# Attention and mixture-of-experts on one core: score rows in both halves of the partitions, units of both passes together, and a longer TensorE program per head

## The chip, the core and the metric

The kernel runs on one core of a Trainium2 chip. A core has five engines that work side by side and meet only at semaphores: TensorE (PE; it multiplies, with weight loads shown apart as PEld), VectorE (DVE), ScalarE (ACT), GpSimd (POOL) and SyncE (SP, which here only issues transfers). The metric is the device time of one execution in microseconds, lower is better.

TensorE's array can be used in parts: a product with 32 output rows takes a column tile of 32, and four such products, each for another quarter of the output partitions, can be under way at a time. A product over more than 64 partitions of its operands takes all 128 rows of the array; one over at most 64 can take a row half.

## The reference

Input x is 4 sequences of 1024 tokens with 128 channels. After a layer norm come 16-head attention (8 channels a head) with relative positions on queries, keys and values, clipped at a distance of 31, and a mixture of 64 experts (6 a token, at most 64 tokens each) beside a shared one. Cut to the attention:

```python
q, k, v = (qkv[0] * scale, qkv[1], qkv[2])
attn = jnp.einsum('bhid,bhjd->bhij', q, k)
qL = jnp.einsum('bhid,hdm->bhim', q, rpe_k_table)
attn = attn + jnp.take_along_axis(qL, idx, axis=-1)
kL = jnp.einsum('bhjd,hdm->bhjm', k * scale, rpe_q_table)
attn = attn + jnp.swapaxes(jnp.take_along_axis(kL, idx, axis=-1), 2, 3)
attn = jax.nn.softmax(attn, axis=-1)
out = jnp.einsum('bhij,bhjd->bhid', attn, v)
...
out = out + jnp.einsum('inbh,hnd->bhid', S, rpe_v_table)
...
x = x + _L0_attn_ref(xn, ...) + _L0_ffn_ref(xn, ...)
```

## The kernel before

A head is one of the 64 pairs of sequence and attention head. Its scores are computed transposed: keys on the partitions, queries in the columns. They are cut into 16 **units**: unit u is the block of 128 keys J = u // 2 against the 512 queries of half u % 2, one PSUM bank. Each head goes through its units twice. **Pass 1** writes banks 0 and 1, and VectorE reads each (L1408, `tops`) for the maxima over keys. **Pass 2** computes the same scores again, less the maximum, into banks 2 and 3, and ScalarE takes the exponential into `PT` (L1096).

The scores are products of split bf16 numbers: 48 rows of `Qs` and `Ks` hold the parts of queries and keys, further rows the maximum in three parts (ROW_M, zeros in pass 1) and the position terms for far distances, at partitions 64 to 78. So a product runs over 73 or 79 partitions and takes all rows of the array. A unit has four column tiles of 32 keys, each in one or two pieces (far below and far above the diagonal). Near the diagonal, within one tile of 32, the position terms come from a window: `WT` holds them in three bf16 parts at partitions 0 to 95, and a product with a stacked identity `eye3` adds 96 columns of them.

The program is written out head by head, from iteration h = -4 to 65, with no loop. Iteration h has 16 **slots** s. Slot s holds unit s of pass 1 of head h + 1, and unit s - 6 of pass 2 of head h (in slots 0 to 5 units 10 to 15 of head h - 1). In odd slots stand the `values` products (PT times `Vst`, four column tiles at 128 rows). Besides: the transposition of the maxima (slot 1, L914), the distance terms (slot 5: transposing `dq_s`, L944, and `tab` times `Ks`), the transposition of results (slot 9, L932), the next head's `dq` (slot 11), the relative values (slot 13, `WP` times `TOE`, 96 in the trace) and `ysel` (slot 15). Each unit waits for the read of the unit two before it in its pass; a wait that stands alone ahead of a product rides on it, and of several all but one become instructions of their own.

`pause(count)` puts semaphore increments on `paced`, for which nobody waits, into TensorE's program. In slots 12 to 15 they fill an iteration up to BLOCK = 1024 instructions; PER_HEAD = 1007 is the count of the others, a weight load and a product being two. For h from 0 to 65 that is 17 pauses (8 or 7 in four iterations that do routing work). The start has 58 and iterations -4 to -2 have 54 each in slot 11.

SyncE issues the transfers of an iteration in a fixed order: `dq_s`, the maxima into `Qs` (needed by pass 2 from slot 6), queries and tables of head h + 4, the windows of head h + 2, keys of head h + 4, then `aj_d` and `dq_d`. After iteration 29 stands the stage of the 64 experts, and after iteration 63 the tail with the output projection.

## Time and profile before

| | us |
|---|---|
| median of 3 runs | 1529.62 (1525.92 to 1534.31) |
| span of the profiled execution | 1522.0 |
| TensorE busy | 1325.6 (87%) |
| VectorE busy | 1111.2 (73%) |
| ScalarE busy | 797.9 (52%) |
| GpSimd busy | 541.3 (36%) |
| mean granted TensorE clock | 0.937 of full |

The profile is of one execution. Its span runs from the first to the last instruction of the program; the timed runs are 7.6 us above it at their median. Register, branch, semaphore and DMA-issuing instructions are not counted as busy. TensorE's clock is granted in two levels, 1.00 being 2.4 GHz and 0.50 being 1.2 GHz. The end of a product is modelled, so the distance from one start to the next is a better measure of what it costs than its duration.

### The profile page before, as it was taken

Reading aid. Unit: us, or ns where it says so; the run is one execution under the profiler, and the core shown is the slowest. Engines: PE = TensorE matmul, PEld = TensorE weight load, DVE = VectorE, ACT = ScalarE, POOL = GpSimd, SP = SyncE. Lnnn points to the kernel's source line nnn. Section 1 sums busy time; section 2 is a strip of 40 time slices with the busy share of each in tenths; the row PEclk is TensorE's granted clock in tenths of the full one; section 3 lists DMA queues with packets and bytes.
Section 4 is the critical chain, followed back from the end, with each engine's and each line's share of the span. In section 5 each row is a group of like instructions: output and inputs, shape, how many; then the busy total and the mean of one; then the engine's idle time right before and its main releaser. Section 6 shows DMA issues by size and latency. Waiting matters only on the chain. (4 is left out here: it accounts for less than half of the span.)

```text
span 1522.0 us, 75140 instructions
## 1 busy us (share of the span) xinstructions
PE 1325.6 (87%) x32698; PEld 895.9 (59%) x32698; DVE 1111.2 (73%) x2461; ACT 797.9 (52%) x1408; POOL 541.3 (36%) x552
## 2 busy tenths in 40 slices
PE   2785399999999999988989899999999999999887
PEld 1352256666666666655668565666666666666555
DVE  7684378888888888887764676777777767777762
ACT  1332135655665666655541455665666555656544
POOL 3453212222222222222434244444444444444423
PEclk9897559999999999999995799999999999999999
DMA  4444546666556555554564566666666666666532
GB/s 97 138 142 138 159 158 200 200 207 193 186 183 191 190 176 183 181 184 153 174 189 145 160 183 182 183 192 198 186 183 196 183 176 180 190 183 183 149 104 58
DMA packets 167209, 260.10 MB, mean 171 GB/s; under 512 B 33980, under 2 KB 89397, under 8 KB 166886
## 3 DMA queue, kind: packets, MB, share of 16 engines
q1 hardware_dynamic: 155414, 248.46, 52.5%
q0 software_dynamic: 11472, 6.83, 3.7%
q8 instruction: 264, 4.33, 1.1%
q14 instruction: 59, 0.48, 0.1%
HBM read 145.14 MB, written 112.37 MB: 169 GB/s over the span
## 5 line engine op out<-in xcount | busy, mean ns | idle before, releaser
L1408 DVE TRANSPOSE_TENSOR_REDUCE tops<-PS 128x16 f32<-128x512 f32 x1024 | 689.7, 699 | 190.1 <-PE PS L697 183.9
L1096 ACT ACTIVATE PT<-PS 128x512 f32<-128x512 f32 x1024 | 590.2, 596 | 423.4 <-PE PS L697 416.1
L697 PE MATMUL PS<-Qs,Ks 73*32 73x512 bf16 (+29 forms) x11904 | 666.4, 322 | 66.8 <-DVE tops L1408 45.6
L697 PEld LDWEIGHTS PS<-Qs,Ks 73*32 73x32 bf16 (+1 forms) x11904 | 308.9, 97 | 266.7 <-DVE tops L1408 94.0
L697 PE MATMUL PS<-PT,Vst 128*9 128x256 f32 (+7 forms) x7552 | 345.4, 286 | 12.6 <-issue 12.1
L638 POOL COPY WP<-PT 128x768 f32<-128x768 f32 x128 | 105.3, 822 | 645.4 <-ACT PT L1096 460.9
L697 PE MATMUL PS<-WT,eye 96*32 96x96 bf16 (+2 forms) x4352 | 294.7, 206 | 0.2 <-issue 0.2
L697 PEld LDWEIGHTS PS<-PT,Vst 128*9 128x9 f32 x7552 | 187.8, 91 | 82.6 <-issue 32.3
L697 PEld LDWEIGHTS PS<-WT,eye 96*32 96x32 bf16 x4352 | 186.8, 99 | 22.5 <-issue 1.2
L657 POOL TENSOR_TENSOR ajp<-dq_s,ajp 128x508 bf16<-128x508 f32 x128 | 147.3, 1151 | 10.4
L626 POOL DMA_INDIRECT acc_d<-XNA,tok_i x64 | 100.8, 1575 | 78.8 <-DMA acc_d<-XNA,tok_i 66.2
L1120 ACT ACTIVATE ajp<-PS 128x508 bf16<-128x508 f32 x128 | 76.8, 600 | 95.4 <-PE PS L697 95.4
L655 POOL CAST ajp<-dq_s 128x508 bf16<-128x508 f32 x128 | 78.7, 615 | 125.2 <-DVE dq_s L1449 125.2
L944 PE MATMUL PS<-ident,dq_s 127*128 127x127 f32 x512 | 86.5, 295 | 39.5 <-DMA dq_s<-dq_d 39.3
L697 PE MATMUL PS<-WP,TOE 128*32 128x32 f32 x6144 | 110.1, 197 | 5.4 <-issue 4.7
L697 PEld LDWEIGHTS PS<-WP,TOE 128*32 128x32 f32 x6144 | 103.8, 111 | 18.3 <-issue 17.4
L1449 DVE TENSOR_TENSOR dq_s<-PS,ajp 128x508 f32<-128x508 f32 x128 | 83.2, 650 | 27.9 <-ACT ajp L1120 27.9
L1115 ACT ACTIVATE dq_e<-PS 128x1024 f32<-128x1024 f32 x64 | 65.6, 1024 | 41.7 <-PE PS L697 41.7
L944 PEld LDWEIGHTS PS<-ident,dq_s 127*128 127x128 f32 x512 | 58.4, 151 | 46.9 <-issue 44.2
L1454 DVE TENSOR_TENSOR Ym<-PS,ymask 128x256 f32<-128x256 f32 x64 | 27.2, 425 | 75.6 <-PE PS L697 75.6
L697 PE MATMUL PS<-PT,WT 128*88 128x512 f32 (+2 forms) x128 | 56.0, 632 | 18.5 <-DVE Ym L1290 6.2
L697 PE MATMUL PS<-tab,Ks 79*128 79x127 bf16 x512 | 53.6, 231 | 0.0
(199 smaller groups left out, 1025.9 us busy)
## 6 DMA issues: line engine op xcount, KB each, us to landing
aj_d<-ajp SPq DMA_DIRECT2D x64, 768.0 KB
WT<-aj_d SPq DMA_DIRECT2D x192, 256.0 KB
dq_d<-dq_e SPq DMA_DIRECT2D x64, 512.0 KB, 5.3
dq_s<-dq_d SPq DMA_DIRECT2D x64, 512.0 KB, 3.9
TOE<-toe_d SPq DMA_DIRECT2D x33, 768.0 KB, 5.8
q_stack<-PT SPq DMA_DIRECT2D x24, 256.0 KB, 2.5
Qs<-q_stack SPq DMA_DIRECT2D x64, 96.0 KB
Ks<-k_stack SPq DMA_DIRECT2D x64, 96.0 KB
```

What stands on the lines that cost most here:

```text
L626: pool.indirect_dma_start(out=acc_d, out_offset=bass.IndirectOffsetOnAxis(ap=tok_i[:, 1 + half, n:n + 1], axis=0), in_=Y[:, n, :], in_offs ...
L638: pool.tensor_copy(WP[:, 4 * part:4 * part + 4, :], src).then_inc(win_in[part], 1)
L655: pool.tensor_copy(low[:, 0], r1).then_inc(aj_mid, 1)
L657: pool.tensor_tensor(low[:, 1], r1, low[:, 0], ALU.subtract).then_inc(aj_parts, 1)
L697: return pe.matmul(o, l, r, start=start, stop=stop, skip_group_check=True)
L944: pe.matmul(PS[:, bank, a * P:a * P + DIST], dq_s[0:DIST, J * P:(J + 1) * P], ident[0:DIST, 0:DIST], start=a == 0, stop=False, is_transpos ...
L1096: act.activation(PT[:, TILE + N * J + 512 * half:TILE + N * J + 512 * half + 512], PS[:, 2 + u % 2, :], ACT.Exp).then_inc(s2_read, 1)
L1115: act.activation(dq_e[:, :], MISC, ACT.Copy).then_inc(dq_copied, 1)
L1120: act.activation(ajp[:, 0, 4 * part:4 * part + 4, 0:DIST], PS[:, 6 + part, :].rearrange("p (a n) -> p a n", n=P)[:, :, 0:DIST], ACT.Copy). ...
L1408: dve.tensor_reduce(tops[:, (h + 1) % 2, s // 2, 16 * (s % 2):16 * (s % 2) + 16], PS[:, s % 2, :].rearrange("p (c i) -> p c i", i=TILE), A ...
L1449: dve.tensor_tensor(dst, src, ajp[:, 0, 4 * part:4 * part + 4, 0:DIST], ALU.subtract).then_inc(aj_copied, 1)
L1454: dve.tensor_tensor(Ym[:, :].rearrange("p (t a x) -> p a t x", t=NJ, x=4), PS[:, 6, 0:256].rearrange("p (a t x) -> p a t x", t=NJ, x=4), y ...
```

## The change

- **Rows.** The rows of the maximum and of the far terms move up to partitions 48 to 62, and the whole stack stands twice: at partitions 0 to 62 and at 64 to 126 (`HALF`). Queries stand in both; of the keys, blocks with even J stand in the lower half and those with odd J in the upper, so `Ks` has half the columns. A score product runs over 57 or 63 partitions and takes one row half of the array.
- **Units together.** In each slot the unit of pass 1 and that of pass 2 have J of opposite parity, thus different row halves. `units` issues them together: the first pieces of both, the second pieces of both, then the windows of both. The waits of both stand ahead of the first product.
- **Windows.** A window needs 96 rows, which don't fit in 64. Parts 0 and 1 are added by one product over 64 rows (`eye3`), part 2 by a second one over 64 rows (`eye64`), of which half are zeros: 136 window products per head in place of 68.
- **Transfers.** Per head 9 for queries and tables in place of 4, 6 for keys in place of 3, 8 for windows in place of 3, 6 for maxima in place of 3.
- **Instructions.** BLOCK goes from 1024 to 1280, PER_HEAD from 1007 to 1157. The 256 more are 136 for window products and their weight loads, 14 waits that stand alone, and 106 pauses: 123 per iteration in place of 17, some 31 behind each of the slots 12 to 15. The whole program has 8441 pauses, where it had 1449.
- **Small.** Key columns are reordered in the projection ahead of the heads, `eye64` is made there by two operations on VectorE, and the fill of `Ks` moves to GpSimd.

```diff
-ROW_M = 64
-ROW_L = 73
-ROW_K = 73
-ROWS = 79
-FAR = ROWS - ROW_M
+ROW_M = 48
+ROW_L = 57
+ROW_K = 57
+ROWS = 63
+HALF = 64
 LOW = DIST - 1
 DROW = 1024 + 128
 SLOTS = 16
-BLOCK = 1024
-PER_HEAD = 1007
-EXTRA = 9
+BLOCK = 1280
+PER_HEAD = 1157
+EXTRA = 10
...
-        Qs = sb("Qs", [ROWS, RING, N], BF16)
-        Ks = sb("Ks", [ROWS, RING, N], BF16)
-        tab = sb("tab", [ROWS, RING, 2, P], BF16)
-        WT = sb("WT", [P, 3, 2 * N])
+        Qs = sb("Qs", [P, RING, N], BF16)
+        Ks = sb("Ks", [P, RING, N // 2], BF16)
+        tab = sb("tab", [P, RING, 3, P], BF16)
+        WT = sb("WT", [P, 3 * 6 * N // 4])
...
+        eye64 = sb("eye64", [P, HALF], BF16)
...
-        QUERIES = 16 * 4
-        KEYS = 16 * 3
+        QUERIES = 16 * 9
+        KEYS = 16 * 6
+        WINDOWS = 16 * 8
+        MAXIMA = 16 * 6
...
-                sp.dma_start(Qs[0:48, r, :], q_stack[hh * HD:hh * HD + HD, :, tok].rearrange("d n t -> (d n) t")).then_inc(stack_in[r], 16)
-                sp.dma_start(tab[0:48, r, :, :],
-                             tab_stack[hh * HD:hh * HD + HD, :, :, :].rearrange("d n v p -> (d n) v p")).then_inc(stack_in[r], 16)
-                sp.dma_start(Qs[ROW_M:ROW_M + 3, r, :], zero_d).then_inc(stack_in[r], 16)
-                sp.dma_start(Qs[ROW_M + 6:ROW_M + 12, r, :], q_far[hh, :, tok]).then_inc(stack_in[r], 16)
+                for side in range(2):
+                    top_row = HALF * side
+                    sp.dma_start(Qs[top_row:top_row + 48, r, :],
+                                 q_stack[hh * HD:hh * HD + HD, :, tok].rearrange("d n t -> (d n) t")).then_inc(stack_in[r], 16)
+                    sp.dma_start(Qs[top_row + ROW_M:top_row + ROW_M + 3, r, :], zero_d).then_inc(stack_in[r], 16)
+                    sp.dma_start(Qs[top_row + ROW_M + 6:top_row + ROW_M + 12, r, :], q_far[hh, :, tok]).then_inc(stack_in[r], 16)
+                for v, row, m in ((0, 0, 0), (1, 0, 1), (1, HALF, 2)):
+                    sp.dma_start(tab[row:row + 48, r, m, :],
+                                 tab_stack[hh * HD:hh * HD + HD, :, v, :].rearrange("d n p -> (d n) p")).then_inc(stack_in[r], 16)
...
+            def load_windows(t):
+                for side in range(2):
+                    for row, planes, part, s in ((0, (0, 4), 0, 0), (TILE, (0, 4), 1, 0), (0, (4, 6), 2, 0), (TILE, (4, 6), 2, 2)):
+                        row += HALF * side
+                        sp.dma_start(WTb[row:row + TILE, t % 3, planes[0]:planes[1], :, :].rearrange("p s j n -> p s (j n)"),
+                                     shear(t % 2, part, side, s, planes[1] - planes[0])).then_inc(wt_in[t % 3], 16)
...
-                    for n in range(3):
-                        sp.dma_start(Qs[ROW_M + n:ROW_M + n + 1, h % RING, :].rearrange("p (c j) -> p c j", j=TILE),
-                                     mparts[:, n, :]).then_inc(mrow_in, 16)
+                    for side in range(2):
+                        for n in range(3):
+                            row = HALF * side + ROW_M + n
+                            sp.dma_start(Qs[row:row + 1, h % RING, :].rearrange("p (c j) -> p c j", j=TILE),
+                                         mparts[:, n, :]).then_inc(mrow_in, 16)
...
+            def near_columns(J, half):
+
+                own = []
+                for s in range(4):
+                    t = 4 * J + s
+                    w = span(max(TILE * (t - 1), 0), min(TILE * (t + 2), N), half)
+                    if w:
+                        own.append((s, w, w[0] - TILE * (t - 1)))
+                return own
+
+            def scores(h, bank, J, half, n):
+
+                ins, row, r = None, HALF * (J % 2), h % RING
+                for s, k, w in pieces(J, half)[n]:
+                    key = P * (J // 2) + TILE * s
+                    ins = mm(PS[TILE * s:TILE * s + TILE, bank, w[0] - 512 * half:w[1] - 512 * half],
+                             Ks[row:row + k, r, key:key + TILE], Qs[row:row + k, r, w[0]:w[1]], start=n == 0)
+                return ins
+
+            def bias(h, bank, J, half, low):
+
+                ins, row = None, HALF * (J % 2)
+                for s, w, a in near_columns(J, half):
+                    eye = eye64[row:row + HALF, TILE * (s // 2):TILE * (s // 2) + TILE] if low else eye3[row:row + HALF, :]
+                    ins = mm(PS[TILE * s:TILE * s + TILE, bank, w[0] - 512 * half:w[1] - 512 * half], eye,
+                             WTb[row:row + HALF, h % 3, 4 + s % 2 if low else s, J // 2, a:a + w[1] - w[0]], start=False)
+                return ins
+
+            def units(first, second):
+
+                last = {}
+                if first is not None:
+                    h, u = first
+                    if u == 0:
+                        pe.wait_ge(stack_in[h % RING], QUERIES * (h // RING + 1))
+                        pe.wait_ge(keys_in[h % RING], KEYS * (h // RING + 1))
+                        pe.wait_ge(wt_in[h % 3], WINDOWS * (h // 3 + 1))
+                    wait(pe, s1_read, SLOTS * h + u - 1)
+                if second is not None:
+                    h, u = second
+                    if u == 0:
+                        pe.wait_ge(mrow_in, MAXIMA * (h + 1))
+                    wait(pe, s2_read, SLOTS * h + u - 1)
+                both = [(k, h, 2 * k + u % 2, u // 2, u % 2) for k, (h, u) in enumerate((first or (0, -1), second or (0, -1))) if u >= 0]
                 for n in range(2):
-                    for own in pieces:
-                        if n < len(own):
-                            s, kind, w = own[n]
-                            k = ROWS if kind == "U" else ROW_L
-                            ins = mm(
-                               PS[TILE * s:TILE * s + TILE, bank, w[0] - 512 * half:w[1] - 512 * half],
-                               Ks[0:k, r, P * J + TILE * s:P * J + TILE * s + TILE],
-                               Qs[0:k, r, w[0]:w[1]], start=n == 0)
-                return bias(bank, half, J, r3) or ins
-
-            def unit(i, c, u, which):
-
-                h, r = c, c % RING
-                ready, read, bank = ((s1_ready, s1_read, 0), (s2_ready, s2_read, 2))[which]
-                if which == 0 and u == 0:
-                    pe.wait_ge(stack_in[r], QUERIES * (h // RING + 1))
-                    pe.wait_ge(keys_in[r], KEYS * (h // RING + 1))
-                    pe.wait_ge(wt_in[h % 3], 48 * (h // 3 + 1))
-                if which == 1 and u == 0:
-                    pe.wait_ge(mrow_in, 48 * (h + 1))
-                wait(pe, read, SLOTS * h + u - 1)
-                J, half = u // 2, u % 2
-                scores(bank + u % 2, half, J, r, h % 3).then_inc(ready, 1)
+                    for k, *unit in both:
+                        last[k] = scores(*unit, n) or last.get(k)
+                for low in range(2):
+                    for k, *unit in both:
+                        last[k] = bias(*unit, low) or last[k]
+                if first is not None:
+                    last[0].then_inc(s1_ready, 1)
+                if second is not None:
+                    last[1].then_inc(s2_ready, 1)
...
-                    if on(1):
-                        unit(i, c + 1, s, 0)
+                    behind = (h, s - LAG) if s >= LAG else (h - 1, s + SLOTS - LAG)
+                    units((h + 1, s) if on(1) else None, behind if 0 <= behind[0] < HEADS else None)
...
-                    if s >= LAG and on(0):
-                        unit(i, c, s - LAG, 1)
-                    if s < LAG and on(-1):
-                        unit(i, c - 1, s + SLOTS - LAG, 1)
...
```

TensorE's rows of slot 12 before (first the unit of pass 1, J = 6, then that of pass 2, J = 3, which meets the diagonal). The sizes are output rows by columns.

```order
L697 MATMUL PS<-Qs,Ks 32x512 x4
L697 MATMUL PS<-Qs,Ks 32x352
L697 MATMUL PS<-Qs,Ks 32x384
L697 MATMUL PS<-Qs,Ks 32x416
L697 MATMUL PS<-Qs,Ks 32x448
L697 MATMUL PS<-Qs,Ks 32x160
L697 MATMUL PS<-Qs,Ks 32x128
L697 MATMUL PS<-Qs,Ks 32x96
L697 MATMUL PS<-Qs,Ks 32x64
L697 MATMUL PS<-WT,eye3 32x96 x3
L697 MATMUL PS<-WT,eye3 32x64
```

And in the changed program, the first twelve rows of the same slot:

```order
L716 MATMUL PS<-Qs,Ks 32x512 x4
L716 MATMUL PS<-Qs,Ks 32x352
L716 MATMUL PS<-Qs,Ks 32x384
L716 MATMUL PS<-Qs,Ks 32x416
L716 MATMUL PS<-Qs,Ks 32x448
L716 MATMUL PS<-Qs,Ks 32x160
L716 MATMUL PS<-Qs,Ks 32x128
L716 MATMUL PS<-Qs,Ks 32x96
L716 MATMUL PS<-Qs,Ks 32x64
L716 MATMUL PS<-WT,eye3 32x96 x3
L716 MATMUL PS<-WT,eye3 32x64
L716 MATMUL PS<-WT,eye64 32x96 x3
```

The scores are the same in number and size, but the two units now use different row halves, and the window is added twice, by `eye3` and by `eye64`. Pauses and waits are not in these rows.

SyncE's rows of one iteration before, from the skewed read of `dq_s` to the store of `aj_d`:

```order
L483 DMA dq_s<-dq_d 128x1024
L488 DMA Qs<-mparts 1x32x32 x3
L452 DMA Qs<-q_stack 48x1024
L453 DMA tab<-tab_stack 48x256
L455 DMA Qs<-zero_d 3x1024
L456 DMA Qs<-q_far 6x1024
L498 DMA WT<-aj_d 32x4x1024 x3
L461 DMA Ks<-k_stack 48x1024
L463 DMA Ks<-k_far 3x1024 x2
L524 DMA aj_d<-ajp 128x3x1024
```

And changed, down to the third pair of windows:

```order
L502 DMA dq_s<-dq_d 128x1024
L509 DMA Qs<-mparts 1x32x32 x6
L457 DMA Qs<-q_stack 48x1024
L459 DMA Qs<-zero_d 3x1024
L460 DMA Qs<-q_far 6x1024
L457 DMA Qs<-q_stack 48x1024
L459 DMA Qs<-zero_d 3x1024
L460 DMA Qs<-q_far 6x1024
L462 DMA tab<-tab_stack 48x128 x3
L488 DMA WT<-aj_d 32x4x512 x2
L488 DMA WT<-aj_d 32x2x512 x2
L488 DMA WT<-aj_d 32x4x512 x2
```

The six maxima still stand ahead of the loads for later heads, and the loads behind them are smaller and more.

## Rows read from the trace of the kernel before

**Rows 1.** The page, busy time and share of the span of each engine.

```profile
PE 1325.6 (87%) x32698; PEld 895.9 (59%) x32698; DVE 1111.2 (73%) x2461; ACT 797.9 (52%) x1408; POOL 541.3 (36%) x552
```

**Rows 2.** L1404: count, ns min/median/max, first and last start; whole span, then 755 to 850.

```profile
L1404 DVE TENSOR_REDUCE top<-tops x64: 580/610/623, 198.4 to 1480.6; 128x32 f32<-128x256 f32 x64
...
L1404 DVE TENSOR_REDUCE top<-tops x2: 580/596/612, 762.6 to 846.6; 128x32 f32<-128x256 f32 x2
```

**Rows 3.** Busy time by stage: PE, PEld, DVE, ACT, POOL; clock, DMA share, GB/s.

```profile
199.00:779.00 580.00, 534.12 (x14621) 358.40 (x14618) 485.03 (x1082) 340.74 (x598) 160.10 (x186) 0.97 0.59 185
...
845.00:1480.00 635.00, 584.52 (x16336) 400.86 (x16332) 463.36 (x953) 372.00 (x653) 266.56 (x259) 0.98 0.63 180
```

**Rows 4.** Pauses (L702), columns as in rows 2: 0 to 20, 165 to 181, 426 to 432 us.

```profile
L702 PEldq EVENT_SEMAPHORE  x58: 51/51/51, 1.0 to 9.7; - x58
...
L702 PEldq EVENT_SEMAPHORE  x54: 51/51/51, 171.6 to 179.9; - x54
...
L702 PEldq EVENT_SEMAPHORE  x17: 51/51/51, 426.2 to 431.6; - x17
```

**Rows 5.** Timeline of TensorE at full clock: start, us, line, operation, tiles, shape, count.

```profile
413.70 0.44 PE L697 MATMUL PS<-Qs,Ks 73*32 73x512 bf16 x6
...
416.41 0.22 PE L697 MATMUL PS<-WT,eye 96*32 96x96 bf16 x4
416.45 0.61 PE L697 MATMUL PS<-PT,Vst 128*9 128x160 f32 x16
...
418.47 0.21 PE L697 MATMUL PS<-WT,eye 96*32 96x96 bf16 x4
418.61 0.65 PE L944 MATMUL PS<-ident,dq_s 127*128 127x127 f32 x4
...
420.53 0.41 PE L697 MATMUL PS<-Qs,Ks 79*32 79x352 bf16 x8
...
427.93 1.63 PE L697 MATMUL PS<-WP,TOE 128*32 128x32 f32 x95
```

**Rows 6.** Busy time around a drop of the clock, then a stretch at half; one timeline row.

```profile
685.00:689.00 4.00, 2.09 (x68) 1.81 (x60) 3.83 (x11) 1.96 (x4) 0.00 (x0) 1.00 0.46 144
689.00:692.00 3.00, 3.00 (x24) 2.51 (x28) 0.00 (x0) 1.46 (x3) 0.51 (x1) 0.52 0.28 72
210.00:231.00 21.00, 21.00 (x305) 12.93 (x301) 13.49 (x27) 9.59 (x16) 3.18 (x5) 0.50 0.45 156
...
690.11 1.05 PE L944 MATMUL PS<-ident,dq_s 127*128 127x127 f32 x4
```

**Rows 7.** Timeline of TensorE at half clock, the iteration after the experts.

```profile
847.22 0.39 PE L914 MATMUL PS<-ident,top 128*32 128x128 f32 x1 [0.93 <-DVE top L1404]
...
848.03 1.06 PE L697 MATMUL PS<-PT,Vst 128*9 128x128 f32 x16
848.88 0.64 PE L697 MATMUL PS<-Qs,Ks 79*32 79x96 bf16 x8
849.31 0.29 PE L697 MATMUL PS<-WT,eye 96*32 96x96 bf16 x4
849.39 1.49 PE L697 MATMUL PS<-Qs,Ks 79*32 79x512 bf16 x16
...
855.17 1.08 PE L944 MATMUL PS<-ident,dq_s 127*128 127x127 f32 x4 [1.49 <-DMA dq_s<-dq_d]
...
857.88 1.04 PE L697 MATMUL PS<-PT,Vst 128*9 128x192 f32 x16
```

**Rows 8.** SyncE's three issues for the maxima in the timeline; their time to landing.

```profile
416.77 1.79 SPq L488 DMA_DIRECT2D Qs<-mparts  x3
...
DMA to landing us min/median/max: 1.7/1.7/3.3
```

**Rows 9.** Groups of VectorE's instructions, 240 to 700 us: busy us, mean ns, idle before.

```profile
L1408 DVE TRANSPOSE_TENSOR_REDUCE tops<-PS 128x16 f32<-128x512 f32 x382 | 258.1, 699 | 43.0 <-PE PS L697 41.3
L1449 DVE TENSOR_TENSOR dq_s<-PS,ajp 128x508 f32<-128x508 f32 x48 | 31.1, 649 | 0.0
```

74 lines of the change are left out of this document (34 added, 40 removed).

## The prediction

> **What bounds the kernel now.** I read the page first. TensorE is busy 1325.6 of 1522.0 us and VectorE 1111.2; no other engine is above 52% [rows 1]. Then the stages. VectorE's `top` reduction (L1404) is done once per head: 64 times, from 198.4 to 1480.6 us, with one hole between 762.6 and 846.6, where the expert stage lies [rows 2]. The other 62 intervals take 1282.2 - 84.0 = 1198.2 us, 19.3 us each; the hole is 84.0 - 19.3 = 65 us more. So: 199 us ahead, 63 iterations at 19.3, 65 us of experts, 42 us of tail [rows 2]. In the iterations TensorE is busy 92% of the time (534.12 of 580, 584.52 of 635), VectorE 84% and 73% [rows 3]. TensorE sets the pace there, with VectorE right behind: 16 reads of score banks at 699 ns are 11.2 of VectorE's roughly 15 us per head [rows 3, 9].
>
> The row that matters most is on neither list of costs. `pause` on TensorE's sequencer is a semaphore increment, and the page does not count it as busy. 58 of them at the program's start run from 1.0 to 9.7 us, so 8.7/57 = 0.153 us each; 54 in a row begin at 171.6 and at 179.9 us, 8.3/53 = 0.157; and of the 17 in one iteration the first begins at 426.2 and the last at 431.6 [rows 4]. The listed duration of 51 ns is not the price: the distance from one start to the next is, and I take 0.151 us, since 1.0 and 9.7 are rounded and the distances inside a run lie between 0.149 and 0.157. Today 17 x 0.151 = 2.6 us of sequencer time per iteration lie mostly under queued products.
>
> **The change part by part.** *The pauses.* An iteration of TensorE goes from 1024 to 1280 instructions. 1280 - 1157 = 123 are pauses (10 or 11 fewer in four iterations that route), where 1024 - 1007 = 17 were. The other 150 are 68 more window products, each a weight load and a product (136), and 14 more waiting instructions. 123 x 0.151 = 18.6 us of sequencer time, all in slots 12 to 15 (31 each, 4.7 us), is almost the whole period of today (19.3). A sequencer that issues pauses issues no products, so this cannot be hidden: an iteration takes at least 18.6 us plus whatever the sequencer does besides. What TensorE has in its queue when a slot's pauses start does run under them. This is the largest term by far, and it has no doubtful price.
>
> *Slots 12 to 15, besides the pauses.* Today this stretch lasts 431.6 + 0.15 - 426.2 = 5.55 us [rows 4], of which 2.57 are pauses, so 3.0 for the rest. In it the 96 relative-value products alone take 1.47 us (427.93 to about 429.4) [rows 5]. Below: only these products, 1.5, if all other issue is quick. Above: 3.0, plus 1.5 if the relative-value products run at half clock. I take 3.5, since the products of slot 13 outnumber what a queue could hold while the rest is shorter. Sum of the stretch: 18.57 + 3.5 = 22.1 us.
>
> *The granted clock.* In a pause slot TensorE has about a microsecond of work in 4.7. In 685 to 689 us it was busy 2.09 of 4.00 us and the granted clock then fell to half (1.2 GHz) in 689 to 692, to come back after a stretch of full work [rows 6]. From 210 to 231 us it was busy all the time and stayed at half [rows 6]. So I expect half clock through the pause slots in each iteration, and a return somewhere in slots 0 to 12. I put the return after slot 5, since the stretch after which it came back at 692 holds the same full-width transpositions (L944) that stand in slot 5 [rows 6].
>
> *Slots 0 to 5, at half clock.* From the iteration after the experts, which ran at half clock [rows 7]: 512 columns of a unit take 848.88 to 849.31 = 0.43 us, its window products 0.08. Now the units of both passes go together, 4 products of one in the upper 64 rows beside 4 of the other in the lower, so a slot costs 0.43 once, where it cost 0.43 twice; but the window part is two products instead of one (0.16 for 0.08). 6 x 0.59 = 3.5 us. Three blocks of values at 848.03 to 848.88 = 0.85 us: 2.6. Transposing `dq_s` with the key products, 855.17 to 857.88: 2.7. L914: 0.4. Together 9.2 us, where the same slots took 857.88 - 846.6 = 11.3 us [rows 2, 7].
>
> *Slots 6 to 12, at full clock.* Today from 420.53 to the first pause at 426.2, 5.7 us [rows 4, 5]. The pairing would free TensorE there, 0.17 us a slot, but VectorE's seven reads (4.9 us) and two subtractions of 0.65 [rows 9] already fill it: no gain. 5.8.
>
> Period: 22.1 + 9.2 + 5.8 = 37.1 us.
>
> *Tiling switches.* Window products are followed by values, same 128-row shape, after 0.04 us (416.41, 416.45); a full-width transposition follows them after 0.14 (418.47, 418.61) [rows 5]. If a change of shape costs this 0.10 us, the new 64-row products add at least two changes to each odd slot, 16 x 0.10 = 1.6 us an iteration; some of it lies under waits for VectorE or under pauses. It is in my range and not in the sum: at most 63 x 1.6 = 100 us. The Trainium skill, TensorEngine Tiling (Array Packing), Key Properties, says that changing the tiling mode, though not the tile, drains TensorE. It gives no duration; a drain at each change is the case of the full 100 us, none is my sum, and the trace of before has no 64-row product to tell.
>
> *SyncE.* Its issues per head grow: maxima 3 to 6, queries 4 to 9, windows 3 to 8, keys 3 to 6, 16 more. Three issues for the maxima take 1.79 us, and the median time to landing is 1.7 us [rows 8]. Six take 3.6. They are issued from 416.77, some 3.1 us after slot 0's products (413.70) [rows 5, 8]; the sixth is issued 3.0 us after the first and lands at 3.1 + 3.0 + 1.7 = 7.8 us. Slot 6 of both passes now waits for it. At half clock slot 6 begins at 9.2 us, so it is hidden; at full clock (slots 0 to 5 in 420.53 - 413.70 = 6.8 us) it would be exposed by 1.0. The other 13 issues more, 8 us if they cost the same 0.6 each, lie under the pauses.
>
> *Around the loop.* Ahead of it a memset moves and two small reductions are added: zero. The tail holds three iterations with pauses (63, 64, 65), 3 x 106 x 0.151 = 48 us more, of which I take 46: 42 + 46 = 88 us.
>
> **Sum.** 199 + 63 x 37.1 + 65 + 88 = 2689 us of span. The median of the three timed runs is 7.6 us above the profiled span (1529.62 against 1522.0): 2697 us.
>
> **Rivals.** (a) *Half clock throughout.* Rows 6 speak for it (210 to 231), the quick return at 692 against. Slots 6 to 12 then scale as slots 0 to 5 did, 11.3 us for 6.8, to 9.6: period 40.9, 199 + 2577 + 65 + 90 + 8 = 2939 us. (b) *The clock returns at once*, or is never lost: slots 0 to 5 wait for the maxima, 7.8 us, then 5.8: period 35.7, 2249 + 360 = 2609 us. With only 1.5 besides the pauses, 33.7 and 2483 us. (c) *The 64-row products do not run side by side.* Then a slot costs 0.43 once more; 6 x 0.43 + 7 x 0.22 = 4.1 us and the switches 1.6: period 42.8, 199 + 2696 + 65 + 90 + 8 = 3058 us. Nothing in before shows two row halves at work at once; four column tiles do overlap (8 products in 0.43 us at 512 columns a tile). The Trainium skill, TensorE: Matmul & The Clock Gate, Part 3, states that row and column tiling compose; by that this case falls away, and I leave it little. (d) *Faster: the pauses are hidden.* It needs a price per pause of a quarter of what rows 4 show. Without the pauses' weight VectorE has 16.1 and 14.1 us of work a head and TensorE 17.8 (busy time of rows 3 over 30 and 33 heads) less 16 x 0.17, plus 1.6 for the switches, 16.7: period 16.7, and 199 + 1052 + 65 + 45 + 8 = 1369 us. The point from which it decides, with 3.5 us of other work in slots 12 to 15 and some 11.5 in slots 0 to 12 at full clock (5.7 + 5.8): 123 p + 15 = 19.3, p = 0.035 us. Rows 4 have 0.15 in a run with nothing else in the queue and inside the iterations alike, so I give it 0.02.
>
> **How the numbers follow.** The forecast's case, return within slots 0 to 12 (2600 to 2850): 0.60. (a) 0.18. (b) 0.13. (c) 0.06. (d) 0.02, and 0.01 for no difference. Leaving out (c), (d) and parts of (a) and (b) gives 2490 to 2900 us. A measurement of this kernel can tell 0.5% from no change; slower by more than that has 0.97.
>
> **What would show it.** In the changed trace: 123 increments per iteration at 0.151 us, some 8440 in all; a period of L1404 of 37 us; PEclk half in slots 12 to 15 and whole by slot 6; slots 0 to 5 in some 9 us; 8 products of both passes in 0.43 us of half clock; TensorE's idle time before products put down to issue, not to VectorE. Wrong I am if the distance between two pauses is under 0.1 us, if slots 0 to 12 take under 13 or over 19 us, or if slot 6 waits for the maxima longer than a microsecond.

## The result and the profile after

| | before | after |
|---|---|---|
| median | 1527.77 us (1520.97 to 1534.31) | 2959.86 us (2955.68 to 2961.57) |
| span of the profiled execution | 1522.0 | 2953.9 |
| TensorE busy | 1325.6 | 1526.1 |
| mean granted clock | 0.937 | 0.657 |
| interval between two `top` reductions | 19.3 | 40.9 |

After takes 1.940 times the time of before (95% interval 1.932 to 1.949). The forecast was 2697 us with a range of 2490 to 2900: the sign and the main term hold, the time is 263 us longer and outside the range.

The page's line of busy times, after, as [rows 1], and two lines of its chain and its groups:

```profile
PE 1526.1 (52%) x36988; PEld 969.6 (33%) x37050; DVE 1121.7 (38%) x2462; ACT 806.6 (27%) x1408; POOL 539.9 (18%) x552
...
issue 22%; PE 18%; DVE 4%; SPq 2%; ACT 1%; DMA 1%
...
L716 PE MATMUL PS<-Qs,Ks 57*32 57x512 bf16 (+29 forms) x11904 | 556.4, 418 | 1271.1 <-issue 1218.3
```

TensorE sits idle 1218 us ahead of score products and the profile names no releaser: in the main its sequencer has not come to them yet. The wait for the maxima hides in this number too. It stands in an instruction of its own ahead of slot 6, and the trace has that instruction for each of 63 heads, 2.2 us long at a mean and over 0.1 us in 61. The pauses and the reductions that mark the iterations, columns as in rows 2 and 4:

```profile
L721 PEldq EVENT_SEMAPHORE  x8441: 51/51/51, 1.0 to 2942.9; - x197
...
L1439 DVE TENSOR_REDUCE top<-tops x64: 580/603/607, 197.7 to 2849.7; 128x32 f32<-128x256 f32 x64
```

One iteration in the timeline of TensorE (1103 to 1145 us; start, us, what, and in brackets the idle time ahead of it), of which these rows stand for the places that the prediction names:

```profile
1103.35 0.63 PE L716 MATMUL PS<-Qs,Ks 57*32 57x512 bf16 x10 [2.98 <-issue]
...
1109.88 0.62 PE L716 MATMUL PS<-PT,Vst 128*9 128x192 f32 x16
1112.18 0.42 PE L716 MATMUL PS<-Qs,Ks 63*32 63x352 bf16 x14 [1.68 <-issue]
...
1112.76 0.20 PE L716 MATMUL PS<-WT,eye 64*32 64x32 bf16 x2
1112.93 0.62 PE L716 MATMUL PS<-PT,Vst 128*9 128x224 f32 x16
...
1118.61 0.41 PE L716 MATMUL PS<-Qs,Ks 63*32 63x512 bf16 x12
1118.86 0.25 PE L716 MATMUL PS<-WT,eye 64*32 64x96 bf16 x8
1123.52 0.63 PE L716 MATMUL PS<-Qs,Ks 63*32 63x224 bf16 x12 [4.41 <-issue]
1123.90 0.39 PE L716 MATMUL PS<-WT,eye 64*32 64x96 bf16 x10
1124.22 1.85 PE L716 MATMUL PS<-WP,TOE 128*32 128x32 f32 x93
...
1133.95 0.63 PE L716 MATMUL PS<-Qs,Ks 63*32 63x512 bf16 x9 [6.95 <-issue]
...
1144.51 0.63 PE L716 MATMUL PS<-Qs,Ks 57*32 57x512 bf16 x10 [2.99 <-issue]
```

Slot 0 begins at 1103.35, slot 6 at 1112.18, slot 12 at 1118.61, and slots 13, 14 and 15 each start behind a gap of pauses. Slot 6 waits for the maxima, though its row says "issue": the instruction that waits for them lasts from 1109.90 to 1112.12, and the last of the six lands at 1112.09. The gap ahead of slot 14, 6.95 us, is longer than the other two of 4.3 to 4.4. The pauses of that iteration show why:

```profile
L721 PEldq EVENT_SEMAPHORE  x31: 51/51/51, 1118.6 to 1123.3; - x31
...
L721 PEldq EVENT_SEMAPHORE  x1: 51/51/51, 1125.9 to 1125.9; - x1
...
L721 PEldq EVENT_SEMAPHORE  x30: 51/51/51, 1129.1 to 1133.6; - x30
...
L721 PEldq EVENT_SEMAPHORE  x31: 51/51/51, 1134.0 to 1138.7; - x31
```

31 pauses take 4.7 us as forecast. But behind the first pause of slot 13, at 1125.9, the next starts at 1129.1: 3.1 us more than the 0.15 between two pauses, in which the sequencer does nothing and nothing holds it by a semaphore. Nearly every iteration has such a hole, of 0.9 to 5 us and about 2.2 at a mean, so the one shown is longer than most. In the 59 iterations without routing or expert work, slots 12 to 15 (first pause to last) take 24.6 us at a mean, where this one takes 25.6, and slots 0 to 12 take 16.3, where this one takes 15.5. The stages, columns as in [rows 3]:

```profile
1103.00:1107.00 4.00, 3.65 (x103) 2.45 (x107) 2.66 (x9) 1.73 (x3) 0.00 (x0) 0.54 0.02 4
1107.00:1110.00 3.00, 2.89 (x76) 2.33 (x72) 2.95 (x6) 2.21 (x6) 0.00 (x0) 1.00 0.05 8
1112.00:1118.60 6.60, 4.92 (x162) 2.87 (x163) 5.67 (x12) 3.31 (x6) 3.47 (x4) 1.00 0.40 110
...
1123.00:1126.00 3.00, 2.48 (x124) 2.38 (x128) 0.72 (x1) 0.60 (x1) 0.00 (x0) 0.50 1.00 279
1126.00:1129.00 3.00, 1.00 (x22) 0.28 (x14) 0.42 (x1) 0.00 (x0) 0.82 (x1) 0.81 1.01 362
...
1134.00:1144.00 10.00, 3.23 (x65) 1.57 (x65) 2.72 (x5) 1.19 (x2) 0.00 (x0) 0.50 0.00 0
```

The clock is at half in the pause slots (0.50) and whole from some 1107 us on, earlier than I had put it. It doesn't stay whole in every iteration. In 28 of the 59 it falls to half again in slots 6 to 12, and these slots 0 to 12 take 17.1 us at a mean, the other 31 take 15.6. One that falls, behind a wait of 1.65 us ahead of slot 6 at 948.14:

```profile
942.60:949.60 7.00, 5.24 (x163) 3.91 (x150) 4.17 (x9) 4.27 (x9) 0.83 (x1) 0.98 0.11 32
949.60:956.00 6.40, 5.66 (x106) 2.53 (x107) 5.16 (x10) 2.79 (x5) 3.47 (x4) 0.50 0.47 126
```

In the hole of the iteration shown first the 16 DMA engines are full (1.01). The queue of TensorE's own instructions, q8, moves pieces of 16,384 bytes. They are 256 instructions each: the page counts 329 of them here and 264 before, and the 84,325 and 67,749 instructions of TensorE make 329.4 and 264.6 times 256. From 1123.0 to 1125.9 us none is under way, and then one (packets, MB, share of the window):

```profile
q8 instruction: 1, 0.02, 4.8%
```

It starts at 1126.0 by its record and takes 1.6 us; the next pause comes 1.5 us behind its end. The piece in use at that time had begun at 1123.5 and was used up at 1126.1. SyncE's six maxima, against three in 1.79 us in [rows 8]:

```profile
1106.71 4.22 SPq L509 DMA_DIRECT2D Qs<-mparts  x6
```

### The profile page after: what moved, and what is told of

It is laid out like the page before. It is cut to its first block and busy times, and to the rows that moved or that the text cites. A ratio compares the mean times of both kernels' runs of the same rounds, so it can differ in the third digit from the quotient of the medians.

```text
span 2953.9 us, 92679 instructions
## 1 busy us (share of the span) xinstructions
PE 1526.1 (52%) x36988; PEld 969.6 (33%) x37050; DVE 1121.7 (38%) x2462; ACT 806.6 (27%) x1408; POOL 539.9 (18%) x552
## 5 line engine op out<-in xcount | busy, mean ns | idle before, releaser
L1443 DVE TRANSPOSE_TENSOR_REDUCE tops<-PS 128x16 f32<-128x512 f32 x1024 | 704.2, 704 | 1536.9 <-PE PS L716 1533.9
L716 PE MATMUL PS<-Qs,Ks 57*32 57x512 bf16 (+29 forms) x11904 | 556.4, 418 | 1271.1 <-issue 1218.3
L716 PEld LDWEIGHTS PS<-Qs,Ks 57*32 57x32 bf16 (+1 forms) x11904 | 197.2, 100 | 1526.5 <-issue 1354.9
L716 PE MATMUL PS<-PT,Vst 128*9 128x256 f32 (+7 forms) x7552 | 454.2, 367 | 3.6 <-issue 3.6
L716 PEld LDWEIGHTS PS<-WT,eye 64*32 64x32 bf16 x8704 | 318.1, 121 | 65.4 <-issue 24.4
L716 PE MATMUL PS<-WT,eye 64*32 64x96 bf16 (+2 forms) x8704 | 328.5, 242 | 0.0
L716 PEld LDWEIGHTS PS<-PT,Vst 128*9 128x9 f32 x7552 | 201.4, 107 | 148.0 <-issue 65.6
L716 PE MATMUL PS<-WP,TOE 128*32 128x32 f32 x6144 | 123.4, 239 | 3.6 <-issue 3.6
L716 PEld LDWEIGHTS PS<-WP,TOE 128*32 128x32 f32 x6144 | 115.3, 156 | 11.9 <-issue 3.8
L716 PE MATMUL PS<-Ym,ysel 128*8 128x256 f32 x512 | 66.5, 613 | 8.8 <-issue 8.8
```

Of the source, the lines that this page charges most:

```text
L716: return pe.matmul(o, l, r, start=start, stop=stop, skip_group_check=True)
L1443: dve.tensor_reduce(tops[:, (h + 1) % 2, s // 2, 16 * (s % 2):16 * (s % 2) + 16], PS[:, s % 2, :].rearrange("p (c i) -> p c i", i=TILE), A ...
```

## Experiments

Two theories stood at first. **Pauses and supply**: nearly all of the loss is the price of the pauses, and most of the 263 us that the forecast missed is the hole, a wait for TensorE's next piece of instructions. **Transfers and coupling**: the changed transfers, the maxima above all, or the waits that two units now share, cost what was missed, and would cost it without pauses too. Each time stands beside before, which took 1514.4 to 1534.0 us over all its runs. Except for e6 each is one run, so differences under some 20 us are not read, and those just above it are weak.

### The hole: e1, e10

**e1**: after, with the program's first pauses raised by half a piece of 256 instructions, so that every later instruction lies elsewhere in its piece. Nothing else changes.

```diff
-START = 58
+START = 186
```

> The changed kernel with 128 more increments at the start of TensorE's program, which shifts everything behind them by 128 instructions and nothing else. Theory (late instructions): the hole of 3.1 us in the pauses behind slot 13 is a wait for the next 16 KB of program, which is asked for late; shifted by 128, no boundary of 256 instructions falls behind the burst of slot 13, the hole goes, and the kernel is 63 x 3.1 = 195 us shorter, about 2765 us. Rival (the place itself): the sequencer stalls there because the burst has to drain; then the hole stays and the time is within 10 us of 2960.

2776.94 us, 183 less than after. The pauses of slots 12 to 14 in one iteration:

```profile
L721 PEldq EVENT_SEMAPHORE  x31: 51/51/51, 1026.8 to 1031.4; - x31
...
L721 PEldq EVENT_SEMAPHORE  x14: 51/51/51, 1034.0 to 1036.0; - x14
...
L721 PEldq EVENT_SEMAPHORE  x18: 51/51/51, 1036.0 to 1038.6; - x18
```

Slot 13's pauses now follow one another from 1034.0 to 1038.6 without a hole, at the same work around them (the burst of 93 relative-value products, the DMA share 0.78 from 1031 to 1034). The stretch from slot 12's first pause to slot 15's last is 22.5 us, where after has 25.6. Over the whole trace I counted TensorE's instructions and took the distances of over 0.6 us from one start to the next that lie at one fixed place modulo 256: in after they are 62 with 135 us, in e1 one with 0.7. So it is the boundary of a piece that waits, and which code stands on it decides the price. The expectation's rival, that the burst has to drain there, is out: the burst is the same and the hole is gone.

The holes are 135 of the 183 us. The means of the 59 plain iterations have the rest: slots 12 to 15 fall from 24.6 to 22.5 us, and slots 0 to 12 from 16.3 to 15.4, though nothing in them was changed. There e1's clock falls again in 11 of 59 iterations and after's in 28, and each such iteration is 1.5 to 1.9 us longer. Why it does so in one and not in the next no run here shows.

**e10**: after with the three large transfers made light from the fourth head on.

```diff
+                    part_ = SPAN if h < 4 else SPAN // 8
...
+                        n_ = N // 2 if t < 3 else 64
...
```

> The changed kernel as it is, 1280 instructions and 123 pauses, with the same light transfers (aj_d, windows, TOE) from the fourth head on; results wrong for these heads. In the changed kernel the hole of 3.1 us behind slot 13 begins at 1126.1, and the transfer engines are full from 1123 to 1129. Theory (the fetch queues behind data): the hole shrinks to under 1 us, and the run is 130 to 195 us shorter than 2960. Rival (the burst of 256 instructions in 2.6 us is simply faster than an undisturbed fetch): the hole keeps 2 us or more, and the run is within 70 us of 2960.

2904.95 us, 55 less; the gaps at the boundary fall from 135 to 89 us. Full DMA engines are about a third of it. The traces have the parts of such a gap (medians over 61 gaps of after and 60 of e10). The packet with the next piece starts 2.5 us behind the first instruction of the piece in use in after, and 1.5 us in e10. It takes 1.0 us in both, and the first instruction of the new piece starts 1.4 us behind its end in both. That is 4.9 and 3.9 us, and the burst uses up its 256 instructions in 2.6. So light transfers shorten only the time until the packet starts, and the rest of the gap stays. When the piece is asked for, the trace does not tell.

### The pauses: e3, e2, e4, e9

**e3**: before, with 106 more pauses and nothing else.

```diff
-BLOCK = 1024
+BLOCK = 1130
```

> The kernel before with BLOCK = 1130: 123 pauses per iteration in place of 17, products and transfers as before. Theory (the pauses alone make the loss): 19 us of pauses, 3.5 us of other work in slots 12 to 15 and 14 us for slots 0 to 12, partly at half clock: period 36.5, so about 2620 us, up to 2800 with late instructions. Rival (half of the loss is of the other parts): clearly under 2300 us.

2844.09 us, 1319 more than before in the same call (1525.33), of a whole loss of 1432. The pauses alone make nine tenths of it. Its trace has no gap at the boundary of a piece. The page:

```profile
L697 PE MATMUL PS<-Qs,Ks 73*32 73x512 bf16 (+29 forms) x11904 | 879.8, 410 | 951.6 <-issue 917.7
```

**e2**: after with the 11 pauses that a program of 1168 instructions leaves, so without the 112 others.

```diff
-BLOCK = 1280
+BLOCK = 1168
```

> The changed kernel with BLOCK = 1168: 11 pauses per iteration in place of 123, everything else as changed. Theory (the pauses are the loss): the period falls from 41.2 to what VectorE and TensorE allow, 16.7 us by the prediction's rival without pauses, so about 1370 us; with a 3 us wait for instructions in one iteration of two, since boundaries now drift through the iteration, up to 1460 us. Rival (the pairing and its waits are part of the loss): then the time stays above the 1528 us of before.

1840.75 us. The forecast's rival (d) had a period of 16.7 us without the pauses' weight; measured are 24.2. Both theories of the expectation had it too fast: the pairing is 315 us slower than before even without pauses. (The two losses do not add: with the pauses in, pairing costs 116 us more, 2959.86 less 2844.09.) One wait of that kernel in its timeline:

```profile
528.13 1.01 PE L716 MATMUL PS<-PT,Vst 128*9 128x128 f32 x10 [4.09 <-issue]
```

And the stretches around it, columns as in [rows 3]:

```profile
520.20:524.00 3.80, 3.74 (x124) 2.35 (x124) 3.12 (x12) 1.93 (x4) 0.00 (x0) 1.00 1.04 338
524.00:528.00 4.00, 0.03 (x3) 0.00 (x0) 1.48 (x4) 0.35 (x1) 0.00 (x0) 0.97 0.91 339
528.00:532.00 4.00, 3.87 (x66) 3.01 (x65) 2.10 (x11) 1.29 (x3) 0.00 (x0) 0.60 0.14 37
```

TensorE waits 4 us in the middle of the values products, for no semaphore, and then works at a granted clock of 0.60, so this wait is paid a second time.

**e4** fills the program up to 1280 instructions by 61 products of one column instead of pauses; **e9** is e4 with START = 186.

```diff
+                    for _ in range(small):
+                        mm(PS[TILE * sq:TILE * sq + TILE, bank, w[0] - 512 * half:w[0] - 512 * half + 1],
+                           Ks[row:row + kk, h % RING, key:key + TILE], Qs[row:row + kk, h % RING, w[0]:w[0] + 1])
```

> The changed kernel, padded to 1280 instructions per iteration all the same, but by weight loads and products of one column (61 pairs, four a slot, into a column that the unit's own first product overwrites) in place of 123 increments. Theory (it is the price of an increment, not the length of the program): a pair costs some 0.02 us, 1.2 us an iteration; period about 17.5 us with no late instructions, about 1420 us. Rival (a program of 1280 instructions per iteration is too long to be fetched): over 1600 us.

> The changed kernel padded to 1280 by products of one column, with the program shifted by 128 instructions. Theory (where a boundary of 256 falls relative to the bulk transfers decides): another time than the 1856 us at START = 58, by 50 us or more, most likely shorter. Rival (the supply of instructions is short at any phase): within 2% of 1856 us.

1856.16 and 1876.57 us. 122 instructions of another kind per head cost 15 us over e2, less than one run can tell from nothing, where 112 pauses cost 1119 (2959.86 less 1840.75): it is the kind of instruction and not the length of the program. Moving this program by 128 instructions does not help: its gaps stay at the boundary (226 and 242 us), now in front of other code. After has 60 pieces that are used up in under 4 us and e1 has none; e4 has 161 of them and e9 still has 126. So e1's cure fits a program with one dense burst an iteration.

### Waits and order in the paired kernel: e5, e7, e11, and e6

**e5** moves the store of `dq_d` from the end of SyncE's list to ScalarE's slot 12; **e7** also issues each pair of units one after the other; **e11** also puts the wait of pass 2's unit behind pass 1's products, as before has it.

```diff
-                    sp.dma_start(dq_d[:, 64:64 + N], dq_e[:, :]).then_inc(dq_out, 16)
+                        act.dma_start(dq_d[:, 64:64 + N], dq_e[:, :]).then_inc(dq_out, 16)
...
                 for k, *unit in both:
+                    if k == 1:
+                        h, u = second
+                        if u == 0:
+                            pe.wait_ge(mrow_in, MAXIMA * (h + 1))
+                        wait(pe, s2_read, SLOTS * h + u - 1)
```

> The changed kernel with 11 pauses per iteration (BLOCK = 1168) and, besides, the store of dq_d issued by ScalarE in slot 12, right behind the copy it needs, in place of SyncE at the end of its list. In the run with 11 pauses and nothing else (1841 us, period 24.2) SyncE's issues for one iteration took some 16 us, the store of dq_d stood last among them, and 262 us were waited for its landing, with the maxima queued behind that wait. Theory (SyncE's chain sets the pace without the pauses): taking the store out of it saves the 4.2 us wait per head and more: period 18 to 20, 1450 to 1560 us. Rival (late instructions or the pairing set the pace): within 3% of 1841 us.

> As the run before the last (11 pauses, store of dq_d on ScalarE, rows in both halves), but TensorE's products of the two units stand one unit after the other in place of interleaved. If only interleaving lets the row halves work at once, TensorE loses some 0.15 us a slot and the run is up to 63 x 2.4 = 150 us longer than with interleaving, where TensorE sets the pace; if the queue overlaps them anyway, or if another engine sets the pace, within 1%.

> The paired kernel without pauses (11 per iteration), with the units issued one after the other and dq_d's store on ScalarE (1848 us so far), now with the wait of pass 2's unit behind the products of pass 1's unit, as the kernel before has it, and pass 1's unit reported done as soon as it is. Nothing else moves. If the waits that both units share cost the time (two or three waits of 0.7 us an iteration were seen in slots 8 to 12), some 1.5 us of the period of 24.2 us go: about 1750 us. Rival: what sets the pace is the late instructions and the clock that is lost behind them, or the transfers; then the time stays within 2% of 1848 us.

1847.93, 1847.64 and 1815.76 us. SyncE's list is not the pace of the paired kernel, nor is the interleaving of the pairs; the shared waits are worth some 32 us. None of them is the 315.

**e6** is e5's move made in the kernel before, in repeated runs.

> The kernel before with the same move of the dq_d store to ScalarE and nothing else. SyncE's list there is 8.5 us long in a period of 19.3, and TensorE waited for dq_s in 20 iterations, 39 us in all. Theory: only those waits can go, so 0 to 2.5% faster, 1490 to 1528 us. Rival (SyncE's order sets the pace before, too): over 5% faster.

1510.8 us (1503.67 to 1514.9) against 1525.6, a ratio of 0.989 (0.985 to 0.994): about 1% faster than before and the fastest version here. TensorE's wait for `dq_s`, first in before, then in e6 (us in total, times, longest):

```profile
PE PS L944 <- DMA dq_s<-dq_d: 39.3, 20, 11.3
```

```profile
PE PS L940 <- DMA dq_s<-dq_d: 25.9, 7, 8.8
```

### The transfers: e12, e13, e14, e16, e15

**e12**: the kernel before, TensorE's program as it was, with the changed kernel's 29 transfers per head for queries, tables, keys, windows and maxima instead of 13; the additional ones carry copies to rows that nothing reads, or a half of what one transfer carried before. **e13** has only the maxima doubled, **e14** all but the maxima, **e16** only the windows in 8 pieces instead of 3.

```diff
+                    for to, first in ((Qs, ROW_M), (Qx, 3)):
                         for n in range(3):
-                        sp.dma_start(Qs[ROW_M + n:ROW_M + n + 1, h % RING, :].rearrange("p (c j) -> p c j", j=TILE),
-                                     mparts[:, n, :]).then_inc(mrow_in, 16)
+                            sp.dma_start(to[first + n:first + n + 1, h % RING, :].rearrange("p (c j) -> p c j", j=TILE),
+                                         mparts[:, n, :]).then_inc(mrow_in, 16)
```

> The kernel before, with 17 pauses and its own TensorE program, but with the changed kernel's transfers: 9 for queries and tables, 6 for keys, 8 for windows and 6 for maxima per head, the additional ones loading copies or halves of the same rows into places that nothing reads. TensorE's program is that of before except for larger numbers in its waits. If the transfers (their number on SyncE's list, or their packets) are what makes the paired kernel without pauses slow, this one takes 1700 to 1840 us. Rival: they are hidden, and TensorE's own program, 68 more window products an iteration and the late instructions, makes the 315 us: then 1525 to 1560 us.

> The kernel before, with 17 pauses, with the maxima alone transferred twice (6 issues in place of 3; the second three go to rows that nothing reads). All else is before's. With all of the changed kernel's transfers the kernel before took 1792 us in place of 1534, and its trace has TensorE idle for the maxima 76 us, for dq_s 91 us (39 before), and busy 148 us longer at a lower mean clock. If the chain from VectorE's maxima over SyncE's six issues to slot 6 is the main cause, this kernel takes 1620 to 1790 us. Rival: the maxima matter only because the rest of SyncE's list runs late; alone they cost under 40 us.

> The counterpart: the kernel before with the changed kernel's 9 transfers for queries and tables, 6 for keys and 8 for windows, but its own 3 for the maxima. If the maxima are the main cause: under 1620 us. Rival: SyncE's longer list (some 18 us of issues, followed by dq_d's store and 5.4 us until dq_s can be read) sets a period of its own: 1700 us and more.

> The kernel before with only the windows cut in 8 transfers in place of 3: the same bytes in pieces of half the size, 5 more issues on SyncE (8 take 3.7 us). If packets and their size matter, a good part of e14's loss is here: 50 us or more. Rival: SyncE's list has room for 2 to 3 us: within 20 us of before.

1791.81, 1757.74, 1685.45 and 1546.44 us: 258, 232, 160 and 21 us more than before in the same call. The parts do not add up (232 and 160 against 258); that they wait beside each other is likely and not shown. Three small transfers more per head, of 2 KB each, cost 232 us. e13's wait for them in the list of waits (us in total, times, longest):

```profile
PE PS L699 <- DMA Qx<-mparts: 126.7, 63, 3.4
```

One slot 6 in its timeline:

```profile
541.12 0.41 PE L699 MATMUL PS<-Qs,Ks 73*32 73x512 bf16 x6 [1.66 <-DMA Qx<-mparts]
```

The stretches ahead of it and behind it, columns as in [rows 3]:

```profile
536.00:541.00 5.00, 3.46 (x76) 2.62 (x73) 3.85 (x7) 2.44 (x5) 0.83 (x1) 1.00 0.10 15
541.00:545.00 4.00, 3.88 (x67) 2.25 (x67) 2.29 (x4) 1.79 (x3) 3.34 (x4) 0.56 0.77 199
545.00:548.00 3.00, 3.00 (x42) 1.56 (x38) 1.70 (x6) 0.92 (x2) 0.19 (x1) 0.50 0.95 302
```

Once in each of 63 heads slot 6 waits, 2.0 us at a mean, where the three maxima of before are hidden. In the iteration shown the clock is then at half over the next stretch of full work; over the whole execution its mean is 0.844, where before has 0.937. The page's sums agree: of e13's 234 us of span, 142 are longer busy time (1467.6 against 1325.6) and 92 longer idle time. The products are the same; so the lost clock costs more than the wait that brings it. e14's loss has another wait, that for `dq_s` (121 us on TensorE against 39).

**e15**: e11, with the three maxima of the upper half issued by ScalarE in slot 3.

```diff
+                    if s == 3 and on(0):
+                        act.wait_ge(mparts_ready, h + 1)
+                        for n in range(3):
+                            row = HALF + ROW_M + n
+                            act.dma_start(Qs[row:row + 1, h % RING, :].rearrange("p (c j) -> p c j", j=TILE),
+                                          mparts[:, n, :]).then_inc(mrow_in, 16)
```

> The paired kernel without pauses, units with waits of their own (1816 us), with the three maxima for the upper half issued by ScalarE in slot 3 in place of SyncE. Slot 6 then waits for three issues on each queue and not for six on one, about 2 us less. If the maxima's chain is the main cause, the time falls by 60 to 130 us. Rival: no more than 30 us, since dq_s, the late instructions and the lost clock stay; or a loss, if ScalarE's exponentials are held up behind the wait and its issues (0.5 us each).

1839.04 us, 23 more than e11, and no gain in any case. The wait for the maxima is gone (45.6 us in e11, under 1 here), but ScalarE's exponentials come later: TensorE waits 77 us for `PT` in all, where e11 had 12; e11's line, then e15's:

```profile
PE PS L712 <- DMA Qs<-mparts: 45.6, 33, 4.9
```

```profile
PE PS L711 <- ACT PT L1121: 73.0, 88, 2.7
```

### Late instructions in the paired kernel: e8, e17, e18

**e8** is e2 with e10's light transfers. **e17** is e11 without the second window product and its weight load (`for low in range(1)`), 1032 instructions per head instead of 1168; **e18** is e17 with light transfers.

> The run with 11 pauses (BLOCK = 1168), but from the fourth head on the three bulk transfers of a head carry little: aj_d is stored as 96 columns of 512 of one part, the windows are read as 64 columns of 512, TOE as an eighth of its columns. The number of transfers, waits and products is the same; the results are wrong for these heads. Theory (TensorE's instructions come late because their 16 KB transfers queue behind saturated data transfers): the 16 transfer engines are no longer full for 6 us an iteration, the waits of 2 to 5 us for instructions shrink, and the period falls from 24.2 to 17 to 20 us: 1400 to 1580 us. Rival (a fetch takes its 3 us whatever else moves, and a denser program meets it more often): over 1750 us.

> The paired kernel without pauses and with a wait of its own for each unit (1816 us), without the second window product (eye64): 68 products and their weight loads less per head, 1032 instructions in place of 1168. The third bf16 part of the position terms near the diagonal is thereby left out of the scores. If the late instructions come from how many instructions TensorE uses up in a short time, they shrink by the half and the time falls to 1640 to 1740 us; 68 window products themselves are only 1.4 us a head of TensorE's queue (0.02 us each at full clock), and TensorE waits elsewhere. Rival: within 40 us of 1816, since transfers and maxima set the pace.

> As the run before, and the large transfers (aj_d's store, the windows, TOE) cut to an eighth from the fourth head on, in number as they were; window contents and relative values are thereby wrong data, the instructions the same. If late instructions and full DMA engines are the two causes, this one comes to 1500 to 1620 us, near the kernel before. Rival: it stays above 1680, since the six maxima and the waits for VectorE are still there.

1752.75, 1756.34 and 1646.47 us. TensorE's waits over the whole span, summed from the list of waits of each kernel (us), and the gaps of over 0.6 us at the boundary of a piece:

| kernel | time | "issue" | maxima | `dq_s` | VectorE `tops` | ScalarE `PT` | gaps at the boundary |
|---|---|---|---|---|---|---|---|
| before | 1527.8 | 29 | 1 | 39 | 46 | 5 | 27 |
| e12 | 1791.8 | 42 | 76 | 91 | 29 | 5 | 40 |
| e2 | 1840.8 | 260 | in "issue" | 54 | 91 | 19 | 234 |
| e11 | 1815.8 | 202 | 46 | 58 | 46 | 12 | 222 |
| e17 | 1756.3 | 151 | 54 | 69 | 57 | 15 | 174 |
| e18 | 1646.5 | 90 | 97 | 30 | 49 | 15 | 105 |

Before's program hardly waits at the boundary, and with the changed kernel's transfers little more (e12, 40 us). The paired one does, for over 200 us. 136 instructions less take 60 us off (e17), light transfers 110 more (e18). The gaps at the boundary fall by 48 and by 69 us in these two steps. e17 also has 68 products less, and the busy time of its TensorE is 52 us shorter; in e18 the wait for `dq_s` falls by 39 us too. So neither step is the price of late pieces alone.

Density alone is not the cause either. Before has 63 pieces that TensorE uses up in 2.8 us, and waits over 0.6 us behind only 6 of them: the packet of the next piece starts 0.35 us behind the first instruction of such a piece (median). In e11 64 pieces are used up in 2.35 us, their packets start 2.2 us behind, and 55 of them wait. The late pieces are thus a matter of how fast 256 instructions are used up and of how late the next packet starts. Full DMA engines explain a part of the second (e8, e10); e12, which has all the transfers and few gaps, shows that they are not enough. What else delays the packet in the paired program stays open.

As the gaps shrink, the maxima's wait comes to the front (54 to 97 us). With both causes lessened (the gaps are still 105 us in e18) the pairing is 119 us slower than before. The rest of the gaps, the six maxima and the clock lost behind each wait are the likely rest, which no run here separates.

## Why the prediction was right or wrong

**The pauses' price: right.** 8441 pauses, 123 an iteration, 0.151 us each; every sixteenth distance is 0.03 to 0.2 us longer, 0.6 us an iteration that I had not read. Nothing hid them, and rival (d)'s condition, a price under 0.035 us, was far off. e3 shows that they alone turn 1525 us into 2844.

**Slots 12 to 15 besides the pauses: the step that failed.** The forecast was 22.1 us, of which 3.5 besides the pauses; the iteration shown takes 25.6. Pauses 18.6, their longer distances 0.6, the work beside them 3.3, close to the 3.5, and 3.1 us of hole. The mean of the plain iterations is 24.6, with a hole of about 2.2. The sum had no term for the supply of instructions. The holes come to 135 us in all, half of the miss of 263, and e1, which takes them away, wins 183 and lands at 2777 us, inside the range. Before shows such gaps in sum for only 27 us, and the idle time put down to issue there was 29; in slot 13 the changed program uses up 256 instructions within 2.6 us, and the next piece can be used only 4.9 us behind the first of them (median).

**Slots 0 to 12: near in sum (15.5 us in the iteration shown, 16.3 at a mean, against 15.0), by luck in part.** Slot 6 starts 8.8 us after slot 0; the forecast had 9.2. But the clock came back at some 1107 us, 3.5 us into the slots and not behind slot 5, and the rest was filled by the wait for the maxima, 1.68 us, which I had said would be hidden at half clock and which was one of my own signs of being wrong ("longer than a microsecond"). Slot 5's last products start at 1109.88, so slots 0 to 5 were done some 2 us sooner than I had them. The maxima landed 8.7 us into the slots where I took 7.8: the first issue came 3.4 us in and not 3.1, the sixth 3.1 us behind the first as forecast, and it landed after 2.3 us and not 1.7. In e3, with before's single units and transfers, the clock came back 5.5 to 12.3 us into the slots in nine iterations of ten, 10.5 at the median; in after 3.5 to 6.3, and 4.2 at the median. The two kernels differ in more than the pairing, so what brings it back sooner is not shown. Slots 6 to 12 took 6.4 us, not 5.8, with waits of 0.69 us for VectorE and 0.65 for ScalarE; in the 28 iterations in which the clock fell again they took longer still (8.0 us in the one at 948.14).

**The half clock in the pause slots: right** (0.50 from 1134 to 1144). Rival (a), half clock throughout, comes to 2939 us, near the measured 2960, and is wrong all the same: 1107 to 1118 runs at 1.00, and e1 without the hole is at 2777. Something of it is there: at a mean 8.0 of the 16.3 us of slots 0 to 12 are at half clock, 4.2 (median) until it comes back and the rest where it falls again. A time that fits does not make its mechanism.

**Row halves side by side: right, rival (c) wrong.** The 12 score products of slot 12's two units take 0.25 us (1118.61 to 1118.86). Before, the same 12 took 0.44 us at the same clock:

```profile
426.58 0.61 PE L697 MATMUL PS<-Qs,Ks 79*32 79x512 bf16 x12
427.02 0.22 PE L697 MATMUL PS<-WT,eye 96*32 96x96 bf16 x4
```

The Trainium skill, TensorE: Matmul & The Clock Gate, Part 3, has row and column tiling compose; the trace agrees.

**Tiling switches: near in size, by one reading.** From window products over 64 rows to values over 128 rows it is 0.17 us for two short products (1112.76 to 1112.93), where before it was 0.04 us without a change of shape [rows 5]: some 0.13 us a change against the 0.10 that I took. The Trainium skill, TensorEngine Tiling (Array Packing), Key Properties, says that a change of mode drains TensorE; the longer distance fits that, and in this kernel it is small.

**Around the loop.** The mean interval explains 62 x 3.8 = 236 us of the miss in span (2953.9 against 2689), the experts' hole is 76 us instead of 65, and the tail 104 instead of 88. The 7.6 us between span and timed median were chance between executions: the profiled one took 2955.68 us at a span of 2953.9.

**What the forecast had for the kernel without pauses** was wrong by much more: 16.7 us a head against 24.2. It took busy times as a bound and the maxima's wait, priced at 1.0 us at full clock, as small. In e13 such a wait, 2.0 us long, costs 3.7 us a head (232 us over 63): 142 of the 234 us of span are longer busy time at a lower mean clock.

## What to carry to other kernels

An instruction that does no work on TensorE's sequencer can cost more than a product: measure the distance from one to the next in the trace before padding a program with it. At a TensorE that is kept busy throughout, price each new wait of one or two microseconds at about double, for the half clock behind it (127 us of waits cost 232 here). Before making an engine's stream denser, look at its instruction queue: a burst that uses up a whole piece faster than the next one comes waits at the boundary, and where the boundary falls is worth a test of its own. And don't take one iteration for all: the hole shown is 3.1 us, the mean 2.2.

## What the runs showed of the hardware

- A semaphore increment on TensorE's sequencer costs 0.151 us from one to the next; 112 of them per head cost 1119 us, and 61 small products with their weight loads in their place 15 us, which one run can't tell from nothing.
- TensorE's instructions come in pieces of 256 (16,384 bytes). Where 256 were used up in 2.6 us, the packet of the next piece started 2.5 us behind the first of them (1.5 with light transfers), took 1.0 us, and its first instruction started 1.4 us later (medians), so TensorE stood for 2.2 us at a mean. Before's bursts of 2.8 us hardly waited: there the packet started 0.35 us behind. Moving the program by 128 instructions was worth 183 us in one kernel and nothing in another.
- With the 16 DMA engines relieved of large transfers the gaps at the boundary fell from 135 to 89 us (e10) and from 234 to 129 us (e2 to e8): instructions and data compete.
- Six transfers of 2 KB rows took SyncE 4.22 us to issue, where three took 1.79. The sixth began 3.1 us behind the first and alone took 1.12 us.
- A wait of 1.66 us was followed by 7 us at a granted clock of 0.50 to 0.56 with TensorE busy 98% of the time (e13).
- Behind the same kind of pauses and waits the clock fell to half again in slots 6 to 12 in 28 of 59 iterations of one program and in 11 of 59 of the same program moved by 128 instructions.
